# Experts' second layer as fp32r halves, with VectorE's row splits and bias adds taken in turns

## What was changed

The second layer takes its operands as fp32r halves. ScalarE computes each Gelu twice, once into float32 `hidden` and once into fp32r `hidden_hi`, and VectorE subtracts them into `hidden_lo`. The weights are split likewise, side by side, so that `hidden_hi` times both halves is one product of 384 columns, and `hidden_lo` times the high half is one of 192; VectorE adds the two 192-column parts of the result, with the bias. VectorE now splits half of the next chunk's rows, does two tiles of output, splits the other half, and does the other two tiles. The new buffers take memory that attention used.

```diff
+        hidden_hi = sb("hidden_hi", [128, 2, FF_CHUNKS, 512], F32R)
+        hidden_lo = sb("hidden_lo", [128, 2, FF_CHUNKS, 512], F32R)
...
+        pj_parts = [w[:, :, :, :].rearrange("p c m n -> p (c m) n") for w in (w_hi, w_lo)]
...
             def second_layer(r, u, e, c):
                 t0, nt = CHUNKS[c]
                 if c == 0:
-                    pe.wait_ge(pj_loaded[u], 16 * r + 16)
-                for i in range(FC_RING):
-
-                    pe.wait_ge(gelu_done[i], e * 6 + 2 * c + 3)
+                    pe.wait_ge(pj_split, e + 1)
                 for t in range(t0, t0 + nt):
                     i, n = y_place(e, t)
                     pe.wait_ge(y_free[i], n + 1)
                     tok = slice(128 * (t - t0), 128 * (t - t0) + 128)
                     for f_ in range(FF_CHUNKS):
-                        last = pe.matmul(ps_y[i][:, 0:HID], hidden[:, c % 2, f_, tok], pj_w_sb[:, u, f_, :],
-                                         start=(f_ == 0), stop=(f_ == FF_CHUNKS - 1))
+                        if t == t0:
+
+                            pe.wait_ge(hidden_split, e * (len(CHUNKS) * FF_CHUNKS) + FF_CHUNKS * c + f_ + 1)
+                        pe.matmul(ps_y[i][:, 0:2 * HID], hidden_hi[:, c % 2, f_, tok], pj_parts[u][:, f_, :],
+                                  start=(f_ == 0), stop=False, skip_group_check=True)
+                        last = pe.matmul(ps_y[i][:, 0:HID], hidden_lo[:, c % 2, f_, tok], pj_parts[u][:, f_, 0:HID],
+                                         start=False, stop=(f_ == FF_CHUNKS - 1), skip_group_check=True)
                     last.then_inc(y_full[i], 1)
...
+            def second_weights_high(n, v):
+
+                loaded, count = pj_ready(n, v)
+                act.wait_ge(loaded, count)
+                apart(act)
+                sc.activation(pj_parts[v][:, :, 0:HID], pj_w_sb[:, v, :, :], ACT.Copy).then_inc(pj_high, 1)
...
                     sc.activation(hidden[:, c % 2, f_, 0:128 * nt], ps_scores[:, i, 0:128 * nt], ACT.Gelu,
+                                  bias=fc_bias[:, e, f_:f_ + 1])
+                    sc.activation(hidden_hi[:, c % 2, f_, 0:128 * nt], ps_scores[:, i, 0:128 * nt], ACT.Gelu,
                                   bias=fc_bias[:, e, f_:f_ + 1]).then_inc(gelu_done[i], 1)
...
                     expert_weights_high(e + 1, 1 - u)
                 gelus(e, 1)
                 whole_x(e, 2)
+                if more:
+                    second_weights_high(e + 1, 1 - u)
                 gelus(e, 2)
                 if more:
                     whole_x(e + 1, 0)
 
             act.wait_ge(bias_loaded, 16 * (1 + EXPERTS))
             expert_weights_high(0, 0)
+            second_weights_high(0, 0)
             whole_x(0, 0)
+
+            act.wait_ge(resid_stored, 16 * GROUPS)
...
+                def split_second(n, v):
+                    loaded, count = pj_ready(n, v)
+                    dve.wait_ge(loaded, count)
+                    dve.wait_ge(pj_high, n + 1)
+                    ve.tensor_tensor(pj_parts[v][:, :, HID:2 * HID], pj_w_sb[:, v, :, :],
+                                     f(pj_parts[v][:, :, 0:HID]), ALU.subtract).then_inc(pj_split, 1)
+
+                def split_hidden(e, c):
+                    for f_ in range(FF_CHUNKS):
+                        dve.wait_ge(gelu_done[f_ % FC_RING], e * 6 + 2 * c + f_ // FC_RING + 2)
+                        tok = slice(0, 128 * CHUNKS[c][1])
+                        ve.tensor_tensor(hidden_lo[:, c % 2, f_, tok], hidden[:, c % 2, f_, tok],
+                                         f(hidden_hi[:, c % 2, f_, tok]), ALU.subtract).then_inc(hidden_split, 1)
...
-                def split_x(e, u, c):
+                def split_x(e, u, c, half):
                     t0, nt = CHUNKS[c]
-                    take_weights(e, u, c)
+                    if half == 0:
+                        take_weights(e, u, c)
                     hl = slice(REST, 128)
-                    for m in range(t0 // 2, (t0 + nt) // 2):
+                    m = t0 // 2 + half
+                    if half < nt // 2:
                         tok = slice(128 * (2 * m - t0), 128 * (2 * m - t0) + 256)
 
                         dve.wait_ge(ex_whole, e * (CAP_TILES // 2) + m + 1)
@@ -1522,9 +1562,9 @@
                         ve.tensor_tensor(x_hi[hl, 1, tok], x_full[hl, 1, :], f(x_hi[hl, 1, tok]),
                                          ALU.subtract).then_inc(ex_turn_free[m % 2], 1)
...
-                def add_bias(e, u, c):
+                def add_bias(e, u, c, some):
                     t0, nt = CHUNKS[c]
-                    for t in range(t0, t0 + nt):
+                    for t in range(t0 + some.start, min(t0 + some.stop, t0 + nt)):
                         i, n = y_place(e, t)
                         dve.wait_ge(y_full[i], n + 1)
 
@@ -1532,6 +1572,10 @@
                         if not (isinstance(e, int) and e == 0 and t < OUT_RING):
                             dve.wait_ge(y_stored[o], e * (16 * CAP_TILES // OUT_RING) + 16 * (t // OUT_RING))
                         ve.tensor_tensor(slot_y[:, o, :], ps_y[i][:, 0:HID], pj_bias[:, e, :], ALU.add
+                                         ).then_inc(y_summed, 1)
+                        dve.wait_ge(y_summed, e * CAP_TILES + t + 1)
+                        apart(dve)
+                        ve.tensor_tensor(slot_y[:, o, :], ps_y[i][:, HID:2 * HID], slot_y[:, o, :], ALU.add
                                          ).then_inc(y_free[i], 1)
                         dve.wait_ge(y_free[i], n + 2)
                         dve.wait_ge(slot_w_made, len(CHUNKS) * e + c + 1)
@@ -1539,18 +1583,25 @@
                                          ALU.mult).then_inc(y_scaled[o], 1)
...
                 def expert(e, u, more):
-                    split_x(e, u, 1)
-                    add_bias(e, u, 0)
-                    if more:
-                        split_weights(e + 1, 1 - u)
-                    split_x(e, u, 2)
-                    add_bias(e, u, 1)
-                    if more:
-                        split_x(e + 1, 1 - u, 0)
-                    add_bias(e, u, 2)
+                    for c in range(len(CHUNKS)):
+                        split_hidden(e, c)
+                        coming = (e, u, c + 1) if c + 1 < len(CHUNKS) else (e + 1, 1 - u, 0)
+                        if c + 1 < len(CHUNKS) or more:
+                            split_x(*coming, 0)
+                        add_bias(e, u, c, range(0, 2))
+                        if c + 1 < len(CHUNKS) or more:
+                            split_x(*coming, 1)
+                        add_bias(e, u, c, range(2, 4))
+                        if c == 0 and more:
+                            split_weights(e + 1, 1 - u)
+                        elif c == 1 and more:
+                            split_second(e + 1, 1 - u)
 
                 split_weights(0, 0)
-                split_x(0, 0, 0)
+                split_second(0, 0)
+                split_x(0, 0, 0, 0)
+                split_x(0, 0, 0, 1)
+                dve.wait_ge(rows_stored, 2 * 16 * GROUPS)
```

More of the change, by code:

```diff
@@ L159, in tower_kernel @@
         ps_ring = pb("ps_ring", [128, RING, 512])
-        resid = sb("resid", [128, SEQS, HID])
-        xin = sb("xin", [128, SEQS, HID])
+        with ExitStack() as attention_only:
+            early = lambda name, shape: attention_only.enter_context(nc.sbuf_tensor(name, shape, F32))
+            resid = early("resid", [128, SEQS, HID])
+            xin = early("xin", [128, SEQS, HID])
+            q_of = [early(f"q{u}", [128, BLOCKS, GROUP, 128]) for u in range(2)]
+            k_of = [early(f"k{u}", [128, BLOCKS, GROUP, 2, 128]) for u in range(2)]
+        hidden_hi = sb("hidden_hi", [128, 2, FF_CHUNKS, 512], F32R)
+        hidden_lo = sb("hidden_lo", [128, 2, FF_CHUNKS, 512], F32R)
+        low_hot_at = sb("low_hot", [128, BLOCKS * GROUP * 128], F32R)
+        high_hot_at = sb("high_hot", [128, BLOCKS * GROUP * 128], F32R)
+        fc_hi = sb("fc_hi", [128, 2, 2, FF], F32R)
+        fc_lo = sb("fc_lo", [128, 2, 2, FF], F32R)
         logits = sb("logits", [128, SEQS, EXPERTS])
@@ L202, in tower_kernel @@
         got_dom = got[:, 2 * GROUP * HID:].rearrange("p (s d) -> p s d", s=GROUP)
[L204 to L211, removed]
         vals_of = [vals[:, :, :, :], work[:, 2560:4096].rearrange("p (s h d) -> p s h d", s=GROUP, h=HEADS)]
@@ L354, in tower_kernel @@
         pj_used = [sem(f"pj_used{u}") for u in range(2)]
+        pj_high = sem("pj_high")
+        pj_split = sem("pj_split")
+        hidden_split = sem("hidden_split")
+        y_summed = sem("y_summed")
+        pj_ready = lambda n, v: (pj_loaded[v], n * 8 + 16 - 8 * v)
         x_loaded = [sem(f"x_loaded{c}") for c in range(3)]
```

## The program it belongs to

```python
cap = int(math.floor(K * TRAIN_CAPACITY * N / E))      # 1280 slots per expert
...
xb = jnp.einsum('nec,nd->ecd', sec_mask, xf)
h = jax.nn.gelu(jnp.einsum('ecd,edf->ecf', xb, fc_w) + fc_b, approximate=False)   # 192 -> 768
out = jnp.einsum('ecf,efd->ecd', h, pj_w) + pj_b                                  # 768 -> 192
y = jnp.einsum('nec,ecd->nd', cb_weight, out)
```

## Where the time went without the edit

| | before |
|---|---|
| median of 3 runs | 1229.31 us (1224.78 to 1237.7) |
| profiled execution | 1228.67 us, span 1226.9 us |
| PE / DVE / ACT / POOL busy, of the span | 1047.1 / 691.7 / 709.6 / 427.6 us |
| experts' stretch 1000 to 1050 us | PE 48.58, DVE 19.50, ACT 21.00, POOL 32.86 us busy, granted clock 1.00 |
| attention part, page's slices 3 to 24 of 40 | PE 8 or 9 tenths busy, granted clock 7 to 9 tenths |
| first layers of three chunks in a row begin | 1001.91 (two tiles), 1010.99 (four), 1027.49 us (four) |
| ScalarE's first Gelu of the chunk begun at 1010.99 | begins at 1012.61 us |
| VectorE's work on one tile of output | bias add 356 ns, scaling 350 ns |

### Profiler output for the unedited kernel

The page is one execution under the profiler, slowest core; times in us unless marked ns, Lnnn a source line. Parts: engine busy times, 40 slices in busy tenths (PEclk is TensorE's granted clock), DMA queues, the critical chain, the costliest instruction groups (busy, mean ns, idle before and its releaser), DMA issues.

```text
span 1226.9 us, 22629 instructions
## 1 busy us (share of the span) xinstructions
PE 1047.1 (85%) x7466; PEld 770.0 (63%) x7466; DVE 691.7 (56%) x3091; ACT 709.6 (58%) x1553; POOL 427.6 (35%) x510
## 2 busy tenths in 40 slices
PE   2688988989889879988988989865499999999996
PEld 1455655556556546656655656533388888889886
DVE  4566768667687676566657555657333343434431
ACT  1137668576688788767767777834334434443432
POOL 7753223232001000122222212220356666576554
PEclk9978989789899889899989998985599999999999
DMA  5110000000000000010110111014635445464442
GB/s 138 45 41 26 15 22 27 20 23 16 14 1 2 1 1 2 1 31 2 32 31 2 32 32 32 3 29 83 107 63 94 86 86 93 71 109 78 72 52 29
DMA packets 49168, 50.40 MB, mean 41 GB/s; under 512 B 14437, under 2 KB 42408, under 8 KB 49064
## 3 DMA queue, kind: packets, MB, share of 16 engines
q0 software_dynamic: 19456, 26.84, 13.9%
q1 hardware_dynamic: 29610, 22.30, 7.0%
HBM read 33.87 MB, written 15.24 MB: 40 GB/s over the span
## 4 chain that ended last, share of the span: by engine, by line
PE 71%; ACT 10%; DVE 7%; issue 5%; POOL 1%; DMA 0%; POOLq 0%; ACTq 0%; DVEq 0%
PE ps_ring L661 13%; PE ps_scores L661 12%; PE ps_ring L653 11%; PE ps_ring L888 9%; PE ps_scores L773 6%; PE ps_ctx L790 5%; PE ps_scores L888 4%; PE ps_scores L776 2%; ACT probs L1007 2%; PE ps_ring L730 1%; PE ps_ring L720 1%; PE ps_ring L719 1%; PE ps_ring L729 1%; ACT probs L1015 1%; ACT prob_t L989 1%
## 5 line engine op out<-in xcount | busy, mean ns | idle before, releaser
L1097 ACT ACTIVATE probs<-ps_scores,fc_bias 128x512 f32<-128x512 f32 (+1 forms) x144 | 88.4, 616 | 162.9 <-PE ps_scores L661 153.9
L535 POOL DMA_INDIRECT out<-z_t,slots_now x80 | 129.7, 1621 | 115.5 <-DVE z_t L1538 95.2
L989 ACT ACTIVATE prob_t<-ps_ring 128x512 f32<-128x512 f32 x192 | 115.0, 599 | 74.9 <-PE ps_ring L653 71.0
L653 PE MATMUL ps_ring<-ident,probs 128*128 128x128 f32 x768 | 132.1, 299 | 20.8 <-DVE x_hi L1164 10.3
L1252 DVE CUSTOM_DVE_ANT_0 probs<-ps_scores,causal 128x128 f32<-128x128 f32 x384 | 89.1, 287 | 75.9 <-PE ps_scores L776 74.3
L661 PE MATMUL ps_ring<-x_hi,w_hi 128*128 128x512 f32 x240 | 110.6, 461 | 22.5 <-DVE x_hi L1164 9.5
L653 PEld LDWEIGHTS ps_ring<-ident,probs 128*128 128x128 f32 x768 | 95.2, 152 | 48.9 <-issue 16.8
L1246 DVE CUSTOM_DVE_ANT_0 probs<-square 128x128 f32<-128x128 f32 x384 | 90.5, 288 | 62.6 <-ACT square L998 56.1
L888 PE MATMUL ps_ring<-work,probs 128*128 128x192 f32 x672 | 117.1, 328 | 7.0 <-issue 4.4
L998 ACT ACTIVATE square<-ps_scores 128x512 f32<-128x512 f32 x192 | 105.1, 602 | 29.2 <-PE ps_scores L773 25.6
L1015 ACT ACTIVATE probs<-probs,neg_max 128x128 f32<-128x128 f32 x384 | 120.9, 395 | 0.7 <-DVE neg_max L1252 0.6
(11 more groups left out here) (214 smaller groups left out, 2319.1 us busy)
## 6 DMA issues: line engine op xcount, KB each, us to landing
work<-pj_w SPq DMA_DIRECT2D x8, 576.0 KB
token_in<-xin SPq DMA_DIRECT2D x8, 384.0 KB, 3.3
out<-resid SPq DMA_DIRECT2D x8, 384.0 KB, 4.2
vals<-fc_w SPq DMA_DIRECT2D x8, 384.0 KB
vals<-fc_w SPq DMA_DIRECT2D x16, 192.0 KB
out<-z_t,slots_now POOLq DMA_INDIRECT x80
token_in<-xin SPq DMA_DIRECT2D x8, 128.0 KB, 4.2
got<-pj_b SPq DMA_DIRECT2D x8, 96.0 KB
```

What stands on the lines that cost most here:

```text
L535: gp.indirect_dma_start(out[:, :], bass.IndirectOffsetOnAxis(slots_now[:, u, 1, t:t + 1], 0), slot_y[:, o, :], None, compute_op=ALU.add).t ...
L653: return pe.transpose(dst, src, ident[0:n, 0:n])
L989: sc.activation(prob_t[:, s % 2, :, :], src.rearrange("p (h q) -> p h q", h=4), ACT.Exp if p is mag else ACT.Copy).then_inc(ring_free[i], 1)
L1097: sc.activation(hidden[:, c % 2, f_, 0:128 * nt], ps_scores[:, i, 0:128 * nt], ACT.Gelu, bias=fc_bias[:, e, f_:f_ + 1]).then_inc(gelu_done ...
```

## Measured

Slower: a run takes 0.84% more time than it did.

The changed kernel takes 1242.61 us (median of 20 runs, 1233.05 to 1259.74) and the kernel before 1233.57 us (median of 20, 1223.82 to 1243.72). The ratio is 1.0084, 95% interval 1.0055 to 1.0112: slower by 0.8%. Ratios leave out disturbed runs, medians don't. The profiled execution has a span of 1237.3 us, against 1226.9.

What follows compares the result with a forecast made beforehand. From 900 us on TensorE was taken as the bound, 97% busy at clock 1.00. Added were 4 us for seven experts and 1 us for eight, written as 38 us, and 5 us for clock: 1270 us, 8 in 10 between 1237 and 1298.

Steps and rivals of the forecast that it cites:

- the price of the second Gelu: ScalarE running each Gelu twice: 1.4 us per 512-column piece and 0.95 us per 256-column piece, where TensorE needs 1.17 and 0.60.
- Four-tile chunks lose 0.2 and 0.5 us: Experts' four-tile chunks: TensorE stalls over 1 us on the last piece; about 16.7 and 16.4 us against 16.5 and 15.9.
- A tile of the second layer takes 1.74 us instead of 1.95: Second layer on TensorE: fp32r products of 384 and 192 columns make a tile 6 x 0.29 us, 2.1 us less per expert.
- The two-tile chunk grows from 9.08 to 13.2 us: Two-tile chunk: late Gelus, splits and bias start the next first layer at 13.2 us; 4 us for each of seven experts.
- The clock: 5 us allowed: TensorE with gaps in its work may be granted less clock, as in the attention part; 5 us allowed.
- The strongest way to the other side: Gelu and VectorE keep up, TensorE stays the bound, 8 x 2.1 us come off: 1212 us; faster by over 1%: 0.12.

## Looking back

### Why the prediction was right in its direction and wrong in its size

The kernel became 0.8% slower (1233.57 to 1242.61 us), because VectorE finishes the split of the next expert's rows 2.4 us later in each two-tile chunk. That costs TensorE the 2.4 us seven times (16.9 us), and 8.5 us more because its clock falls to half behind the wait (a 512-column product every 0.43 us instead of every 0.23, behind six of seven waits). The four-tile chunks give 13 us back, by a second layer that starts earlier and has cheaper products. The prediction named the wait and this chunk, and forecast 1270 us, 41 us more than the 1229.3 us it started from; the measured slowdown of 9.0 us is less than a quarter of that. The measured time lies in its range, 1237 to 1298 us, close to the low end, and a change within 1% had been given a chance of 0.12.

**The step that failed: the price of the second Gelu.** The prediction took a pair of Gelus as twice the duration of one, 1.4 us for 512 columns and 0.95 us for 256. Back to back they overlap, and pairs came every 1.17 and 0.71 us. The section "What ACT_TABLE_LOAD costs" of the Trainium skill's page ScalarE: Activation LUTs says that back-to-back ACTIVATEs overlap by about 93 ns; the trace roughly agrees, with 0.11 us. On six pairs the error is 1.4 us in every chunk, so it went into all 23 turns from one chunk to the next: some 32 us, about all by which the chunks were forecast too long.

- *Four-tile chunks lose 0.2 and 0.5 us.* Wrong in sign. A pair of Gelus at 1.17 us keeps step with TensorE, which needs 1.17 us for the five products of a piece. In second chunks the last piece is ready 9.4 us after the first layer began, not 10.7, and TensorE, which is there after 8.9 us (forecast 9.5), stalls 0.5 us instead of over 1. With one Gelu instead of two this stall was gone and the chunk took 14.3 us. Second chunks went from 16.13 to 14.93 us. Of these 1.2 us, 0.9 us come from the start of the second layer, which no longer waits for all six Gelus (7.46 us after the first layer's start, where it was 8.39), and 0.3 us from its four tiles, as the stall takes back most of what the products save. No run changed that wait by itself, so its share is read from the traces. First chunks, freed of the falling clock by filling TensorE's wait, sum to 128.3 us where they were 132.0.
- *A tile of the second layer takes 1.74 us instead of 1.95.* Right: 1.72 us.
- *The two-tile chunk grows from 9.08 to 13.2 us.* Right in kind, too large: its Gelus end at 5.4 us, not 7.0, its first half is split at 7.9 us, not 9.6, two tiles of bias take 2.5 us (2.2 forecast), and it ends at 11.9 us in the expert read closely, 11.8 on average. It began from 9.4 us: the 9.08 came from the chain of waits, which dates the chunk's start 0.3 us late. So +2.4 us, not +4. Both parts of the change share in it: with both splits ahead of the bias the stretch was 10.5 us, with one Gelu alone 10.8, with both edits 9.6.
- *The clock: 5 us allowed.* Right in kind, too small, and with no working behind it, so its being near is in part luck. Putting 3 us of throwaway products on TensorE into the wait left the two-tile stretch at 11.8 us and took 8.5 us off the chunks behind it, with no half clock left in the experts. With both splits ahead of the bias, filling what was left of the wait took 6.8 us off these chunks, and the median went from 1234.0 to 1222.3 us.

The sum as the profiles have it: 16.9 (two-tile chunks) - 9.6 (second chunks) - 3.7 (first chunks at full clock) + 8.5 (clock) = 12.1 us within the experts, beside 9.0 us between the medians and 10.4 us between the two spans. The prediction had 28 us for the two-tile chunks, 8 us for the four-tile ones (its 0.2 and 0.5 us rounded up to 1 us an expert) and 5 us for the clock; it wrote the first two together as 38 us, but they make 36. So the two-tile chunks were forecast 11 us too long, the four-tile ones 21 us, and the clock 3.5 us too cheap. A loss that the prediction had no term for stands inside the -3.7 us: ScalarE's table load delays two first chunks at full clock by some 3.6 us in all, where it cost TensorE 0.1 us in each of them before.

The strongest way to the other side in the prediction was that Gelu and VectorE keep up and 17 us come off, 1212 us. In the four-tile chunks they nearly kept up, and 13 us came off. With one Gelu (the low half of the hidden units zero) and both splits ahead of the bias, so that the latency was nearly gone from the two-tile chunk as well, the kernel took 1208.8 us. The price of a tile's products was forecast well. That 1208.8 us comes near the 1212 us is in part luck, as more than half of the gain in its second chunks, 1.0 of 1.8 us, is the earlier start of the second layer and not cheaper products. What the longer chain through ScalarE and VectorE costs was overstated, but it was still more than the gain.

### What to carry to other kernels

When an engine does the same work twice, price the second one by the step between starts, not by the duration of one: here 0.58 us and not 0.69 us, and over six pairs in each chunk that turned a loss in the four-tile chunks into a gain. Follow each chunk size by itself: the small chunk hides least and lost all that the large ones won. When TensorE has to wait for a couple of microseconds, look at the products behind the wait too; a cheap test is to give it throwaway products there, and if the kernel gets faster the clock was part of the price.

### What the runs showed of the hardware

- The granted clock fell to half (1.2 GHz) behind waits of 3.1 to 3.7 us in six of seven cases, behind 2.6 to 3.0 us in seven of seven, behind 2.0 to 2.3 us in five of seven, and behind 1.4 to 1.6 us or less never, out of 28. Longer waits were not sure to bring it: one of 3.3 us was followed by products at full rate. In one case it set in during the wait (granted clock 0.72 from 1056 to 1058 us, before a first product at 1058.50), in another only after several products at full rate (first product at 1100.79, steps of 0.43 us from 1101.87). The Trainium skill's page TensorE: Matmul & The Clock Gate, Part 1, says that the throttled state is the default and that activity releases it, and its table has two states, half and full rate; the 512-column products' steps of 0.43 and 0.23 us agree with the two.
- Throwaway products in a wait made the chunks behind it faster, though TensorE did more: by 8.5 us over the kernel with 16 of them in each wait, and by 6.8 us with 10 of them in the shorter waits.
- An fp32r product of 192 columns right behind one of 384 costs little for being narrow: the pair follows the last pair after 0.29 us, and its 576 columns would take 0.26 us at the rate of the 512-column products (0.234 us each).
- ScalarE loads its function table for 1.28 us once in each of the three turns of its loop over expert pairs, and never for the last pair, which stands outside the loop; the functions are the same in both. Before, it came in an idle stretch of ScalarE and first layers behind it took 7.25 instead of 7.11 us. With two Gelus for each piece there is no slack left: at full clock (wait filled) two of the three first layers that met it (the third is the cold first one) took 8.40 us, with TensorE idle for 1.0 us until a Gelu had freed its buffer, and their chunks 17.2 instead of 15.4 us, some 3.6 us in all. That the load is the reason was read from the times at which it stands in the trace and wasn't tried by itself.
